# Modulation computed with features on partitions, in a two-layer adaLN transformer kernel

### What is the reference?

```python
# x: (4, 256, 256); c: (4, 256); wmod: (256, 6 * 256); for each of the two layers
mod = (_silu(c) @ wmod).reshape(c.shape[0], 6, 1, -1)
sa, ca, ga, sb, cb, gb = (mod[:, i] for i in range(6))
ga = (2 * (ga >= 0) - 1) * jnp.maximum(jnp.abs(ga), 0.25)
gb = (2 * (gb >= 0) - 1) * jnp.maximum(jnp.abs(gb), 0.25)
h = _layernorm(x, axis=-1) * (1 + ca) + sa
x = x + ga * attn(h)      # 16 heads of 16, causal, rope, softmax
h = _layernorm(x, axis=-1) * (1 + cb) + sb
x = x + gb * ffn(h)       # experts
```

### What does the change do?

Shifts and scales (`mt`) are now products with the weights as the stationary operand, so that features come out on partitions. Gates alone stay rows, in a job `gm` that reads PSUM directly. The row job `mod` is gone. Only the first half of layer 0 is computed at the head; the other three halves and both gate jobs go among batch 0's score units. The second batch's rope follows the first batch's maxima. In batch 0 of layer 0 the stacks of batch 1 start one unit later. Loads are reordered to match.

```diff
+            if (L, b) == (0, 0):
+                steps = [[], [], [("stq", 0, 0)], [("stq", 0, 1), ("stk", 0, 0)], [("stq", 1, 0), 0], [("stq", 1, 1), 1],
+                         [("stk", 1, 0), 2], [3], [4, 5], [6], [7, 8], [9], [10, 11], [], ["mT"], []]
...
+        if (L, b) == (0, 0) and first:
+            late = {2: ("mt", 0, 1), 3: ("gm", 0), 4: ("mt", 1, 0), 5: ("mt", 1, 1), 6: ("gm", 1)}
+            if u in late:
+                job(*late[u])
...
-    job("mod", 0, 0)
     job("mt", 0, 0)
...
-    job("mod", 0, 1)
-    job("mod", 0, 2)
     job("xT", 0, ATT, 1)
     for j in range(TB):
         stack(0, 0, j)
         job("qk", 0, 1, j)
-    job("mt", 0, 1)
-    for i in range(3):
-        maxima(0, 0, 4 * i, 4 * i + 4)
-        job("mod", 1, i)
+    maxima(0, 0, 0, NMX)
     values(0, 1)
     job("mT", 0, 0)
-    for half in range(2):
-        job("mt", 1, half)
...
                 if b == 1:
-                    load_small("rope")
-            for i in (1, 2):
-                load_wmod(0, i)
-            load_small("identb")
-            for i in range(3):
-                load_wmod(1, i)
-            for name in ("maskQ", "msel", "maskT", "wo0", "wr0", "iota", "wsel0"):
+                    for name in ("rope", "identb", "maskQ", "maskT", "msel"):
+                        load_small(name)
+            load_small("wo0")
+            for L in range(2):
+                for i in range(1 - L, 3):
+                    load_wmod(L, i)
+            for name in ("wr0", "iota", "wsel0"):
                 load_small(name)
...
-                if kind == "mod":
-                    L, i = key
+                if kind == "mt":
+                    L, half = key
                     pe.wait_ge(silu_ready, L + 1)
-                    need(pe, f"wmod{L}_{i}")
-                    for c in range(DC):
-                        last = mm(pb[0:B, :], scT[:, L, c, :], wmod[:, L, c, i * 512:(i + 1) * 512],
-                                  start=c == 0, stop=c == DC - 1)
-                elif kind == "mt":
-                    L, half = key
-                    need(pe, "identf")
-                    after(pe, "mod", (L, 2 * half))
+                    need(pe, *(f"wmod{L}_{i}" for i in ((0,), (1, 2))[half]))
                     for q, col in enumerate(range(3 * D * half, 3 * D * half + 4 * P, P)):
-                        last = nc.tensor.transpose(pb[:, q * B:(q + 1) * B], modr[L][0:B, col:col + P],
-                                                   small["identf"][0:B, 0:B])
+                        for c in range(DC):
+                            last = mm(pb[:, q * B:(q + 1) * B], wmod[:, L, c, col:col + P], scT[:, L, c, :],
+                                      start=c == 0, stop=c == DC - 1)
+                elif kind == "gm":
+                    L, = key
+                    need(pe, *(f"wmod{L}_{i}" for i in (1, 2)))
+                    for g in range(2):
+                        col = (3 * g + 2) * D
+                        for c in range(DC):
+                            last = mm(pb[0:B, g * D:(g + 1) * D], scT[:, L, c, :], wmod[:, L, c, col:col + D],
+                                      start=c == 0, stop=c == DC - 1)
...
-                elif kind == "mod":
-                    L, i = key
-                    after_pe(dve, kind, key)
-                    vec.tensor_copy(modr[L][0:B, i * 512:(i + 1) * 512], pb[0:B, :]).then_inc(done[kind], 1)
                 elif kind == "mt":
...
-                    if half:
-
-                        g = modr[L][0:B, :].rearrange("p (g k d) -> p g k d", g=2, k=3)[:, :, 2, :]
-                        a, s = tmp[0:B, :, :], gate4[:, L, :, :]
-                        link(vec.scalar_tensor_tensor(a, g, -1.0, g, ALU.mult, ALU.max))
-                        vec.tensor_scalar(s, g, 0.0, 2.0, ALU.is_ge, ALU.mult)
-                        link(vec.tensor_scalar(a, a, 0.25, None, ALU.max))
-                        vec.scalar_tensor_tensor(s, s, -1.0, a, ALU.add, ALU.mult).then_inc(gates_ready, 1)
+                elif kind == "gm":
+                    L, = key
+                    after_pe(dve, kind, key)
+                    g = pb[0:B, :].rearrange("p (g d) -> p g d", g=2)
+                    a, s = tmp[0:B, :, :], gate4[:, L, :, :]
+                    vec.tensor_scalar(s, g, 0.0, 2.0, ALU.is_ge, ALU.mult)
+                    link(vec.tensor_scalar(a, g, -1.0, 0.25, ALU.mult, ALU.max))
+                    link(vec.tensor_tensor(a, g, a, ALU.max))
+                    vec.scalar_tensor_tensor(s, s, -1.0, a, ALU.add, ALU.mult).then_inc(done[kind], 1)
```

More of the change, by code:

```diff
@@ L589, in build @@
         wmod, at = carve(wreg, 0, (2, DC, 6 * D))
-        modr = [carve(wreg, at + w, (6 * D,))[0] for w in (0, 6 * D)]
         kt_at = qk_at + NH * S
@@ L643, in build @@
         silu_ready = sem("silu_ready")
-        gates_ready = sem("gates_ready")
         wb_loaded = [sem(f"ld_wb1_{e}") for e in range(E)]
@@ L803, in save_gates @@
             def save_gates(L):
-                sp.wait_ge(gates_ready, L + 1)
+                after(sp, "gm", (L,))
                 sp.dma_start(gates_dram[L].rearrange("g b d -> b g d"), gate4[:, L, :, :]).then_inc(gates_saved, 16)
```

### Where does the old version spend its time?

How to read it: one execution, slowest core, us unless ns; L and a number is a source line. 1 busy time by engine, 2 the same in 40 slices (tenths; PEclk the granted TensorE clock), 3 DMA queues, 4 the chain that set the end, 5 groups by cost and what they waited for, 6 DMA issues and landing times.

```text
span 757.9 us, 13060 instructions
## 1 busy us (share of the span) xinstructions
PE 681.0 (90%) x4732; PEld 585.0 (77%) x4732; DVE 524.1 (69%) x1003; ACT 320.5 (42%) x528; POOL 304.3 (40%) x352
## 2 busy tenths in 40 slices
PE   5959999979999898998999999787936999999993
PEld 2548888968888677877787888676836999999993
DVE  3778797686665775676868578595535777777772
ACT  1333543445544447437273734362731333333330
POOL 5231220015443553435133410001552777777751
PEclk9979999999999999999999999997967999999997
DMA  8452000000000000005200000566653667666652
GB/s 287 131 239 110 1 2 1 1 1 1 1 1 1 1 0 1 1 1 179 86 16 1 16 0 16 191 229 244 231 191 98 175 157 183 152 183 150 184 140 71
DMA packets 23265, 69.66 MB, mean 92 GB/s; under 512 B 3919, under 2 KB 9439, under 8 KB 22675
## 3 DMA queue, kind: packets, MB, share of 16 engines
q1 hardware_dynamic: 14002, 40.18, 15.2%
q0 software_dynamic: 9200, 28.65, 14.5%
HBM read 52.02 MB, written 17.84 MB: 92 GB/s over the span
## 4 chain that ended last, share of the span: by engine, by line
PE 37%; DVE 18%; issue 6%; DMA 3%; ACT 2%; POOL 1%; POOLq 0%; DVEq 0%; SPq 0%; ACTq 0%
PE psum L1085 5%; PE psum L1013 4%; DVE gate_up L1679 4%; DVE hidden L1689 3%; PE psum L1052 3%; PE psum L976 3%; PE psum L1093 2%; PE psum L1030 2%; PE psum L1113 2%; PE psum L903 2%; PE psum L1043 1%; PE psum L912 1%; PE psum L978 1%; PE psum L1074 1%; PE psum L964 1%
## 5 line engine op out<-in xcount | busy, mean ns | idle before, releaser
L1013 PE MATMUL psum<-hT_split,wgu_split 128*128 128x512 f32 x408 | 101.5, 398 | 1.6 <-issue 1.3
L1137 ACT ACTIVATE arena<-psum 96x1024 bf16<-96x1024 bf16 (+5 forms) x96 | 67.8, 739 | 55.7 <-PE psum L903 33.2
L1013 PEld LDWEIGHTS psum<-hT_split,wgu_split 128*128 128x128 f32 x408 | 74.8, 188 | 17.5 <-issue 2.4
L1215 ACT ACTIVATE arena<-psum 128x768 f32<-128x768 f32 x64 | 51.7, 809 | 78.7 <-PE psum L964 78.6
L976 PE MATMUL psum<-arena 128*128 128x256 f32 x256 | 78.6, 389 | 1.6 <-ACT arena L1215 1.6
L1811 POOL TENSOR_TENSOR wgu_split<-expert_weights,wgu_split 128x512 fp32r<-128x512 f32 (+1 forms) x34 | 43.7, 1287 | 89.9 <-ACT wgu_split L1251 89.9
L1113 PE MATMUL psum<-down_split,hidden_split 128*128 128x256 f32 x483 | 72.5, 291 | 0.0
L1475 DVE RECIPROCAL arena<-psum 64x256 f32<-64x256 f32 x32 | 56.3, 1759 | 15.6 <-PE psum L978 15.0
L1454 DVE TENSOR_REDUCE arena<-psum 128x2 f32<-128x512 f32 (+1 forms) x96 | 60.9, 679 | 6.1 <-PE psum L931 5.6
L1113 PEld LDWEIGHTS psum<-down_split,hidden_split 128*128 128x128 f32 x483 | 62.1, 190 | 0.0
L1030 PE MATMUL psum<-wd_split,hidden_split 128*128 128x256 f32 (+1 forms) x408 | 59.6, 296 | 1.0 <-DVE hidden_split L1574 1.0
(11 more groups left out here) (206 smaller groups left out, 1564.1 us busy)
## 6 DMA issues: line engine op xcount, KB each, us to landing
expert_weights<-in_wgu SPq DMA_DIRECT2D x1, 4224.0 KB, 12.7
lora_rows_dram<-lora_rows_out SPq DMA_DIRECT2D x8, 512.0 KB, 5.3
lora_b<-in_wb SPq DMA_DIRECT2D x8, 448.0 KB, 4.6
gate_rows_dram<-base_rows_out SPq DMA_DIRECT2D x8, 448.0 KB, 4.8
up_rows_dram<-base_rows_out SPq DMA_DIRECT2D x8, 448.0 KB, 2.9
expert_weights<-in_wmod SPq DMA_DIRECT2D x6, 512.0 KB, 7.3
expert_weights<-in_wd SPq DMA_DIRECT2D x1, 2176.0 KB, 18.5
expert_weights<-in_wbase SPq DMA_DIRECT2D x1, 1792.0 KB, 9.2
```

Source lines behind the costliest of these rows:

```text
L1013: last = mm(pb, wgs[:, n % 2, w, c, int(kind == "u"), :], hTs[:, d, c, :], start=t == 0, stop=t == len(terms) - 1)
L1137: nc.scalar.activation(dst, src, ACT.Copy).then_inc(done[kind], 1)
```

### What were the times without the change?

| | |
|---|---|
| median of 3 runs | 761.0 us |
| profiled execution, its time / its span | 759.67 us / 757.9 us |
| TensorE busy | 681.0 us (90%) |
| VectorE busy | 524.1 us (69%) |
| ScalarE busy | 320.5 us (42%) |
| GpSimd busy | 304.3 us (40%) |
| mean granted TensorE clock | 0.966 |

### What was predicted before the run?

A chain through several engines bounds the kernel to about 50 us, then TensorE. Terms 10.2 + 1.1 + 1.0 - 9.2 - 1.5 gave near 2 us less, up to 6 with overlap; 4 taken: 757 us, range 750 to 762 us.

### What happened to the run time?

The kernel now needs 0.93% more time.

The kernel with the change takes 767.71 us (median of 4 runs, 766.08 to 774.6) beside 760.9 us (760.03 to 765.2). The ratio is 1.0093, with an interval of 1.005 to 1.0136: 0.9% slower. The forecast was 757 us, with a range of 750 to 762 us, so both the side and the range were missed. A result within 1% either way had the largest chance, 0.69, and came about, but on the side of a loss.

A forecast was written before the change was run, and what follows sets the result against it.

The forecast's parts named there:

- The clock: At 45 to 55 us, granted 0.50 and 0.63: a smaller dent in TensorE's clock may give 1 us.
- The run-up: Chain ahead of the second batch's stacking: stacking can start near 40.4 us, 10.2 us sooner than 50.65 us.
- the 3.6 us of second-layer copies and gates ahead of rope: VectorE, 41.0 to 44.6 us: the second layer's copies and gates no longer stand ahead of rope, 3.6 us more gained.
- The part ahead of the maxima: Head and VectorE's copies and gates up to the maxima: the maxima should end about 6.6 us sooner in all.
- the eight products: At the head: eight short matmuls, estimated 1.5 us, replace row matmuls, a copy and transposes; hT about 3 us sooner.
- Better overlap of the short matmuls: Jobs where TensorE is full: net gain near 2 us, up to 6 if short matmuls overlap better; 4 taken.
- The second unit's scores ahead of the stacks: At the second batch's stacking: with the second unit's scores ahead of it, TensorE saves another 1.1 us.
- The products' price: Where TensorE is full: three transposed modulations at 1.8 us and two gate products at 1.88 us each add 9.2 us.
- The waits: Where TensorE is full: VectorE takes some 6 us more, so maxima and reciprocals hold the bank ring up, 1.5 us.
- The rival named in the prediction: VectorE, full from 65 us, sets the pace of batch 0's scores; gate chains delay maxima and everything behind: 764 us.

### Why was the prediction wrong?

The main cause of the slower kernel: the change takes the modulation out of a stretch in which TensorE waits for other engines and puts five jobs of it (three transposed modulations, two gate products) among the score units of batch 0, where TensorE has little time to spare. The run-up to the second batch's stacks got 7.84 us shorter (42.81 us, not 50.65 us). The stretch behind it, up to the transpose of the second batch's maxima, got 12.06 us longer (37.59 us, not 25.53 us). The difference, 4.22 us, goes through: the first expert stage's matmuls at 248.24 us still start 4.21 us later than before, and the kernel before, made 3.52 us late at that transpose by ten extra VectorE operations, took 3.7 us more in all.

With the same five jobs moved back ahead of the score units, in their new form, the stretch took 26.19 us, the transpose came at 77.89 us instead of 80.40 us, and the kernel took 764.24 us, 3.2 us more than the kernel before beside it. So the place of the jobs is shown for 2.5 of the 4.22 us. By the medians it is about half of the 6.8 us between 767.71 and 760.9 us. The rest of the loss is still there with the jobs moved back. In that kernel rope of the second batch starts 1.03 us later than before (45.65 us, not 44.62 us), behind gates that VectorE now makes among the maxima; that this is the reason is argued from the trace. With the jobs left in place and half of their products left out (some 4.5 us), the kernel took 764.9 us, 2.8 us less than with all of them, with overlapping intervals.

The terms of the prediction added up to a gain of 1.6 us, and it forecast 4. It failed in four steps and was right in two.

- **The clock was to give 1 us and took 1.5 us.** This step had the wrong sign. It was argued that a shorter wait makes a smaller dent in the clock, read as 0.50 and 0.63 from 45 to 55 us. From 45 to 50 us TensorE ran no matmul, so half the clock cost nothing there; in the stretch itself 25.53 x 0.06, 1.5 us, was lost in all before the change. After the change the same dent cost 7.00 x 0.19, 1.3 us (granted 0.81 from 43 to 50 us), and a new fall cost 5.00 x 0.34, 1.7 us (0.66 from 65 to 70 us). TensorE's clock fell from 2.4 to 1.2 GHz at 65.8 us, behind waits of 0.96 us and less and one of the jobs of 4 columns, and rose again at 69.6 us. The Trainium skill, "TensorE: Matmul & The Clock Gate", "What's actually happening", says that the gate follows how busy the array has lately been; the trace agrees in that the clock fell behind waits and thin work, not in the full stretch from 50 to 60 us. The size isn't sure: in a repeat of the kernel before, the stretch took 26.82 us at 0.89, a loss of 3.0 us. The kernel before, its repeat and the kernel before made late lost 1.5, 3.0 and 2.1 us there to the clock, the four kernels with the five jobs in the stretch 3.0 to 5.6 us.
- **The run-up was mis-sized by 2.4 us.** Forecast was 10.2 us. Of this the 3.6 us of second-layer copies and gates ahead of rope came as said: the maxima's transpose moved by 4.32 us (41.23 to 36.91 us) and rope by 7.87 us (44.62 to 36.75 us). The part ahead of the maxima was to be 6.6 us. At the head the eight products were put at 1.5 us and took 3.55 us, as matmuls at the head run at half speed: the same 16 records, two for each product, take 1.90 us later on. The profile before showed it already, with a row product of 3.57 us at 6.98 us and 1.88 us at 31.14 us. So the head gave 1.42 us and not 3. Then TensorE idled 2.73 us where row products had kept it busy before, and the first stacks and queries behind it ran at half the clock (2.34 us for twenty transposes that take 1.28 us, 1.84 us for a query product of 1.29 us).
- **Better overlap of the short matmuls was to add up to 4 us, and the forecast took 2.4 us of it.** No row gave a reason for it, and nothing of it came: the five jobs cost 9.0 us, their price without overlap.
- **The second unit's scores ahead of the stacks were to save 1.1 us and saved nothing.** With the old order of the steps back in, the stretch took 37.61 us instead of 37.59 us: ten matmuls had left it, and TensorE idled 0.55 us more in it. The kernel took 769.23 us, with an interval (1.009 to 1.0134) that overlaps the change's (1.005 to 1.0136).
- **The products' price was right.** Forecast were 9.2 us for the five jobs in the full stretch; by their starts they take 9.0 us. The transposed job loads 16 sets of weights for 4 columns each, at 0.11 us from start to start. The Trainium skill, "TensorE: Matmul & The Clock Gate", section "LDWEIGHTS (loading the stationary operand)", gives a load time of the number of columns over 1.2 in ns, an estimate of 107 ns for 128 columns; the trace agrees in the stretch, while at the head a set took 0.22 us.
- **The waits were right in size.** 1.5 us were forecast; TensorE's idle time in the stretch rose by 1.33 us (1.62 less 0.29 us).

With the misses put in, 1.6 us of gain less 2.4 (run-up), 1.1 (second unit) and 2.5 us (clock) is a loss of 4.4 us, near the 4.22 us seen. The stretch grew by 12.06 us although 1.1 us of scores left it; products (9.0), idle time (1.33) and clock (1.5) leave 1.3 us of that, which weren't taken apart.

The rival named in the prediction, VectorE as the pace maker of the stretch, was near in time, but by luck. With the gates made by one VectorE operation instead of four, VectorE had 2.6 us less work in the stretch, which still took 38.98 us (34.3 us in time at the full clock, where the change has 34.6 us), and the kernel 767.28 us.

Two things stay open. The median rose by 6.8 us (interval 3.8 to 10.3 us), and the later transpose explains some 4.2 us. The slow twelve matmuls of the first expert stage at 250 us, 1.56 us in the trace after the change, can't be put down to it: they are in three of eight traces, one of them of the kernel before, unchanged. And the store of the first lora rows took 6.31 us in the changed kernel and 5.24 us before, with TensorE waiting 6.15 and 5.12 us behind it. Three of the four kernels made from the change show 6.2 to 6.4 us there and the fourth 5.3 us; the kernel before made late and the repeat of it show 5.3 and 5.4 us. Why wasn't tried.

### What carries over to other kernels?

Work that hides in another engine's wait is free only there; before it is moved, read for the place that it leaves and the one that it enters which engine ends last. A term that is right for TensorE at 2.4 GHz can be wrong by a factor of two at the head of a kernel (3.55 us for records of 1.90 us here) and behind a wait. Two traces of one unchanged kernel lay 1.3 us apart in one stretch and 1.57 us in another, where the clock may or may not fall: repeat the kernel before with a profile before giving such a place to the change, and look how far the profiled execution is from its kernel's median.

### What was not expected of the hardware?

- **Less work, same time, in one trace.** With half of the late products left out (some 4.5 us of TensorE's work) the stretch took 37.27 us instead of 37.59 us, as the clock fell twice and TensorE idled 3.2 us instead of 1.62 us. That execution took 768.39 us, 3.5 us above the median of its kernel; the medians, 764.9 and 767.71 us, lie 2.8 us apart, with overlapping intervals.
- **Behind the same wait of 0.96 us the clock fell to half, or didn't.** The same twelve matmuls of the first expert stage behind it took 3.04 us in the kernel before and in the one with ten extra VectorE operations, and 4.60 and 4.61 us in the changed kernel and in a repeat of the kernel before. The Trainium skill, "TensorE: Matmul & The Clock Gate", section "What's actually happening", says that one kernel has a different count of slow matmuls from run to run at its start; here the count differed between two runs of one kernel at 246 us as well.
- **Reading PSUM costs VectorE more.** A 4 x 512 operation with a scalar took 0.67 us from PSUM in the new gates and 0.41 us from SBUF in the old ones, so the dropped copies come back in part. The Trainium skill, "VectorE: DVE Perf Modes", section "Why PSUM operands drop a tier", says that fp32 from PSUM runs without the speed-up; the rows agree.
- **The granted clock reads 1.00 at the head while matmuls take twice their time.** Sixteen records of 4 columns took 3.55 us at 6.96 us and 1.90 us at 48.72 us, each in a window with a granted clock of 1.00. At the head the durations, not that column, tell the level.
